# C rows of a selective scan: VectorE reads them from SBUF by a broadcast DMA instead of from PSUM

### What does this kernel compute?

```python
def step(h, inp):
    dt_t, B_t, C_t, u_t = inp
    dA = jnp.exp(dt_t[..., None] * A)
    h = dA * h + dt_t[..., None] * B_t[:, None, :] * u_t[..., None]
    y = jnp.einsum('bdn,bn->bd', h, C_t)
    return (h, y)
...
y = ys.swapaxes(0, 1) + xc * D_skip
y = y * jax.nn.silu(z)
```

### Which lines change?

VectorE's C rows are now loaded like GpSimd's: a DMA of SyncE's queue broadcasts a row of 375 numbers from DRAM to 128 partitions of SBUF, in a ring ccd of four rows of its own (18 such loads of 187.5 KB a turn beside the 14 of GpSimd and 8 of B). The one-hot weights, the split of C in two parts and TensorE's matmuls into cb are gone. The PSUM bank that cb had goes to pj, which has two banks now: a projection waits for the evacuation of the one before the last.

```diff
-    DA, CB = 4, 1
+    DA = 4
...
-        pick = m.sb("pick", [64, len(DVE_N), 128], F32R)
...
-        bc = m.sb("bc", [64, 2, L], F32R)
         bb = m.sb("bb", [128, 4, BN, H])
-        cc = m.sb("cc", [128, 4, H])
+        ccp, ccd = m.sb("ccp", [128, 4, H]), m.sb("ccd", [128, 4, H])
...
-        da, cb, py, pj = m.ps("da", (128, DA, 512)), m.ps("cb", (128, CB, 512)), m.ps("py"), m.ps("pj", (128, 512))
-
-        w_loaded, a_step, picks, taps = m.sem("w_loaded"), m.sem("a_step"), m.sem("picks"), m.sem("taps")
-        ident_made, pick_made, pads = m.sem("ident_made"), m.sem("pick_made"), m.sem("pads")
+        da, py, pj = m.ps("da", (128, DA, 512)), m.ps("py"), m.ps("pj")
...
-        def product_row(r):
-
-            return r // len(POOL_N) % 2, POOL_N[r % len(POOL_N)]
+        def product_row(own, r):
+
+            return r // len(own) % 2, own[r % len(own)]
 
         def c_slot(d, r):
 
             return (r + 2 * d) % 4
 
+        def c_landed(n, q, d, r):
+
+            return 4 * n * (q - d) + 16 * ((r + n * d) // 4) + 16
+
         def bank(n_parity):
-            return pj[:, 0:H]
+            return pj[:, n_parity, 0:H]
...
-            def load_c(e, r):
-
-                k, n = product_row(r)
-                s = c_slot(e, r % (NP // NG))
+            def load_c(e, r, own, dst, loaded):
+                r %= 2 * len(own)
+                k, n = product_row(own, r)
+                s = c_slot(e, r)
                 src = brow_s[e][D_STATE + n:D_STATE + n + 1, k * H:(k + 1) * H]
                 src = bass.AP(src.tensor, src.offset, [[0, 128]] + [list(x) for x in src.ap])
-                sp.dma_start(cc[:, s:s + 1], src).then_inc(c_loaded[s], 16)
+                sp.dma_start(dst[:, s:s + 1], src).then_inc(loaded[s], 16)
...
-                load_c(0, r)
+                load_c(0, r, DVE_N, ccd, cd_loaded)
+                load_c(0, r, POOL_N, ccp, cp_loaded)
...
-                def next_c(e, r):
+                def next_cp(e, r):
                     sp.wait_ge(hcp_ready, NP * q + NG * (r - 3))
-                    load_c(e, r % (NP // NG))
+                    load_c(e, r, POOL_N, ccp, cp_loaded)
+
+                def next_cd(e, r):
+                    sp.wait_ge(hcd_ready, ND * q + NG * (r - 3))
+                    load_c(e, r, DVE_N, ccd, cd_loaded)
...
-                def c_free(r):
-                    k, n = product_row(r - 4)
-                    return (r - 4) // len(POOL_N) * UNITS // 2 + 2 * n + 5
+                def c_free(own, r, late):
+                    k, n = product_row(own, r - 4)
+                    return (r - 4) // len(own) * UNITS // 2 + 2 * n + late
 
                 for r in range(4, NP // NG):
-                    events.append((c_free(r), lambda r=r: next_c(d, r)))
+                    events.append((c_free(POOL_N, r, 5), lambda r=r: next_cp(d, r)))
+                for r in range(4, ND // NG):
+                    events.append((c_free(DVE_N, r, 3), lambda r=r: next_cd(d, r)))
...
+                    for x in range(4):
+                        r, rd = NP // NG + x, ND // NG + x
+                        events.append((max(ROWS_AT + 1, c_free(DVE_N, rd, 3)), lambda rd=rd: next_cd(1 - d, rd)))
+                        events.append((max(ROWS_AT + 1, c_free(POOL_N, r, 5)), lambda r=r: next_cp(1 - d, r)))
...
-                if not (isinstance(n, int) and n < 1):
-                    pe.wait_ge(pj_read, n)
+                if not (isinstance(n, int) and n < 2):
+                    pe.wait_ge(pj_read, n - 1)
...
-                    last = nc.tensor.matmul(pj[0:X_ROWS, 0:H], w_x[:, e, c], u[:, e, c, g * H:(g + 1) * H],
+                    last = nc.tensor.matmul(pj[0:X_ROWS, par, 0:H], w_x[:, e, c], u[:, e, c, g * H:(g + 1) * H],
...
-                pe.wait_ge(bc_ready, 2 * q + 2)
-
-                def c_rows(r):
-
-
-                    k, n = r // len(DVE_N), r % len(DVE_N)
-                    if not (first and r < CB):
-                        pe.wait_ge(hcd_ready, ND * q + NG * (r - CB + 1))
-                    nc.tensor.matmul(cb[:, r % CB, 0:W], pick[:, n], bc[:, d, k * (L - W):k * (L - W) + W],
-                                     start=True, stop=True).then_inc(cb_ready, 1)
-
-                c_rows(0)
+
...
                         pe.wait_ge(hcd_ready, ND * q + x + 1)
-                        if c == NG - 1 and x // NG + 1 < ND // NG:
-                            c_rows(x // NG + 1)
                     nc.tensor.matmul(py[:, c, 0:H], ident[:], (hcp if by_pool(n) else hcd)[:, x % 4], start=False,
...
-                nc.scalar.activation(xp[:, g * H:(g + 1) * H], pj[0:X_ROWS, 0:H], ACT.Copy).then_inc(pj_read, 1)
+                nc.scalar.activation(xp[:, g * H:(g + 1) * H], pj[0:X_ROWS, par, 0:H], ACT.Copy).then_inc(pj_read, 1)
...
-                    at(45, lambda: act.wait_ge(bc_ready, 2 * f))
...
                     if c == 0:
-                        pool.wait_ge(c_loaded[s], 56 * (q - d) + 16 * ((x // NG + 14 * d) // 4) + 16)
+                        pool.wait_ge(cp_loaded[s], c_landed(NP // NG, q, d, x // NG))
...
                     pool.wait_ge(scanned, UNITS * q + j + 1)
-                    nc.gpsimd.tensor_tensor(hcp[:, x % 4], hs[:, n, c], cc[:, s], ALU.mult).then_inc(hcp_ready, 1)
+                    nc.gpsimd.tensor_tensor(hcp[:, x % 4], hs[:, n, c], ccp[:, s], ALU.mult).then_inc(hcp_ready, 1)
...
-            dve.wait_ge(pick_made, 3)
-            nc.vector.tensor_copy(pick[:], pick_f).then_inc(picks, 1)
...
-            def split_bc(f, e, read):
-
-                dve.wait_ge(pj_read, read)
-                if not (isinstance(f, int) and f < 2):
-                    dve.wait_ge(cb_ready, ND // NG * (f - 1))
-                nc.vector.tensor_copy(bc[:, e], xp[0:64]).then_inc(bc_ready, 1)
-                dve.wait_ge(bc_ready, 2 * f + 1)
-                nc.vector.tensor_tensor(bc[32:64, e], xp[32:64], bc[32:64, e], ALU.subtract).then_inc(bc_ready, 1)
...
-                    at(47, lambda: split_bc(f, e, uses(q) + XP[1] + 1))
...
                     k, n, c = unit(j)
                     x = product(j)
-                    r = x // NG
+                    s = c_slot(d, x // NG)
                     if c == 0:
-                        dve.wait_ge(cb_ready, ND // NG * q + r + 1)
+                        dve.wait_ge(cd_loaded[s], c_landed(ND // NG, q, d, x // NG))
                     if not (first and x < 4):
                         dve.wait_ge(summed, UNITS * q + freed(j, x))
                     dve.wait_ge(scanned, UNITS * q + j + 1)
-                    nc.vector.tensor_tensor(hcd[:, x % 4], hs[:, n, c], cb[:, r % CB, k:k + H], ALU.mult).then_inc(hcd_ready, 1)
+                    nc.vector.tensor_tensor(hcd[:, x % 4], hs[:, n, c], ccd[:, s], ALU.mult).then_inc(hcd_ready, 1)
```

More of the change, by code:

```diff
@@ L337, in stage_mamba @@
     X_ROWS = 96
-    W = H + 1
     ROWS_AT = 50
-    DA, CB = 4, 1
+    DA = 4
     POOL_N = tuple(range(1, D_STATE - 2, 2))
@@ L373, in stage_mamba @@
         ost = m.sb("ost", [D, 2, H])
-        pick_f = hs[0:64].rearrange("p n c t -> p (n c t)")[:, 0:len(DVE_N) * 128].rearrange("p (n m) -> p n m", m=128)
-        da, cb, py, pj = m.ps("da", (128, DA, 512)), m.ps("cb", (128, CB, 512)), m.ps("py"), m.ps("pj", (128, 512))
-        w_loaded, a_step, picks, taps = m.sem("w_loaded"), m.sem("a_step"), m.sem("picks"), m.sem("taps")
-        ident_made, pick_made, pads = m.sem("ident_made"), m.sem("pick_made"), m.sem("pads")
+        da, py, pj = m.ps("da", (128, DA, 512)), m.ps("py"), m.ps("pj")
+        w_loaded, a_step, taps = m.sem("w_loaded"), m.sem("a_step"), m.sem("taps")
+        ident_made, pads = m.sem("ident_made"), m.sem("pads")
         x_loaded = [m.sem(f"x_loaded{d}") for d in range(2)]
         b_loaded = [m.sem(f"b_loaded{g}") for g in range(4)]
-        c_loaded = [m.sem(f"c_loaded{r}") for r in range(4)]
+        cp_loaded = [m.sem(f"cp_loaded{r}") for r in range(4)]
+        cd_loaded = [m.sem(f"cd_loaded{r}") for r in range(4)]
         brow_stored, skip_made = m.sem("brow_stored"), m.sem("skip_made")
         pj_done, pj_read = m.sem("pj_done"), m.sem("pj_read")
-        silu_done, bc_ready, soft_step = m.sem("silu_done"), m.sem("bc_ready"), m.sem("soft_step")
+        silu_done, soft_step = m.sem("silu_done"), m.sem("soft_step")
         dt_ready, du_ready = m.sem("dt_ready"), m.sem("du_ready")
-        da_ready, dbu_ready, scanned, cb_ready = m.sem("da_ready"), m.sem("dbu_ready"), m.sem("scanned"), m.sem("cb_ready")
+        da_ready, dbu_ready, scanned = m.sem("da_ready"), m.sem("dbu_ready"), m.sem("scanned")
         hcd_ready, hcp_ready = m.sem("hcd_ready"), m.sem("hcp_ready")
@@ L529, in turn @@
                         events.append((max(ROWS_AT + 1, (g - 3) * BN * NG), lambda g=g: next_b(1 - d, g, max(ROWS_AT + 1, (g - 3) * BN * NG))))
-                    for r in range(NP // NG, NP // NG + 4):
-                        events.append((max(ROWS_AT + 1, c_free(r)), lambda r=r: next_c(1 - d, r)))
```

(14 more changed lines are left out.)

### What did one profiled run look like?

The page is one execution under the profiler, slowest core; times in us unless marked ns, Lnnn a source line. Parts: engine busy times, 40 slices in busy tenths (PEclk is TensorE's granted clock), DMA queues, the critical chain, the costliest instruction groups (busy, mean ns, idle before and its releaser), DMA issues. The chain is left out here.

```text
span 4581.1 us, 57198 instructions
## 1 busy us (share of the span) xinstructions
PE 3052.9 (67%) x13196; PEld 2099.5 (46%) x13196; DVE 2997.2 (65%) x6463; ACT 2162.9 (47%) x4259; POOL 2859.6 (62%) x3277
## 2 busy tenths in 40 slices
PE   3288888888889884123704899999899993021780
PEld 1134444444444442122601787778778783011770
DVE  4468888988888896422621778777878884221662
ACT  1155555555555552002501777777777782001550
POOL 2168898988888894106504877877877852146440
PEclk6588999989998996556955999999999996555995
DMA  9234443444434442254631000000000001262763
GB/s 149 76 96 111 100 107 94 112 99 105 103 93 110 105 105 65 74 180 141 203 81 50 1 11 5 9 11 5 11 9 9 4 8 35 90 200 63 231 226 88
DMA packets 318708, 386.56 MB, mean 84 GB/s; under 512 B 29091, under 2 KB 285124, under 8 KB 308436
## 3 DMA queue, kind: packets, MB, share of 16 engines
q1 hardware_dynamic: 239308, 293.55, 25.1%
q10 hardware_dynamic: 61640, 68.25, 4.6%
q0 software_dynamic: 17472, 21.66, 1.6%
HBM read 285.07 MB, written 98.22 MB: 84 GB/s over the span
## 5 line engine op out<-in xcount | busy, mean ns | idle before, releaser
L808 POOL TENSOR_TENSOR mb_dbu<-mb_du,mb_bb 128x375 f32<-128x375 f32 x1024 | 943.4, 942 | 134.6 <-DVE mb_du L847 70.4
L759 ACT ACTIVATE mb_da<-mb_dt,mb_a_neg 128x375 f32<-128x375 f32 x1024 | 559.3, 569 | 340.3 <-DVE mb_hs L894 293.7
L2053 POOL TENSOR_TENSOR at_pr<-at_pr,at_gs 125x750 f32<-125x750 f32 x384 | 551.8, 1437 | 30.3
L649 PE MATMUL mb_py<-mb_hcd,mb_ident 128*128 128x375 f32 x1152 | 527.4, 545 | 31.7 <-DVE mb_hcd L886 31.6
L894 DVE TENSOR_TENSOR_SCAN mb_hs<-mb_da,mb_hs,mb_dbu 128x375 f32<-128x375 f32 x512 | 488.0, 984 | 11.1 <-ACT mb_da L759 6.2
L894 DVE TENSOR_TENSOR_SCAN mb_hs<-mb_da,mb_dbu 128x375 f32<-128x375 f32 x512 | 455.4, 924 | 57.9 <-ACT mb_da L759 26.9
L794 POOL TENSOR_TENSOR mb_hcp<-mb_hs,mb_cc 128x375 f32<-128x375 f32 x448 | 424.0, 946 | 76.9 <-DVE mb_hs L894 69.9
L1972 DVE TENSOR_REDUCE at_mx<-at_sc 125x1 f32<-125x750 f32 x384 | 357.8, 932 | 156.7 <-PE at_sc L1758 156.1
L1964 DVE TENSOR_TENSOR at_plo<-at_pt,at_phi 125x375 fp32r<-125x375 f32 x768 | 384.3, 541 | 71.5 <-ACT at_phi L1859 65.4
L886 DVE TENSOR_TENSOR mb_hcd<-mb_hs,mb_cb 128x375 f32<-128x375 f32 x576 | 302.0, 526 | 115.8 <-PE mb_cb L632 115.6
L1770 PE MATMUL at_pt<-at_ident,at_pr 125*125 125x125 f32 x2304 | 357.0, 290 | 29.1 <-DVE at_plo L1964 15.4
(11 more groups left out here) (230 smaller groups left out, 6520.6 us busy)
## 6 DMA issues: line engine op xcount, KB each, us to landing
mb_bb<-brow SPq DMA_DIRECT2D x128, 750.0 KB, 5.6
f_wb<-wsc SPq DMA_DIRECT2D x62, 1028.0 KB, 5.5
mb_cc<-brow SPq DMA_DIRECT2D x224, 187.5 KB, 3.3
wsc<-f_ws ACTq DMA_DIRECT2D x16, 1024.0 KB, 7.2
f_xg<-xs SPq DMA_DIRECT2D x62, 193.5 KB, 5.5
n_h<-h SPq DMA_DIRECT2D x24, 375.0 KB
h<-n_h ACTq DMA_DIRECT2D x24, 375.0 KB
xT<-n_xT ACTq DMA_DIRECT2D x24, 375.0 KB
```

Of the source, the lines that this page charges most:

```text
L649: nc.tensor.matmul(py[:, c, 0:H], ident[:], (hcp if by_pool(n) else hcd)[:, x % 4], start=False, stop=(at_j % (UNITS // 2) >= UNITS // 2 - ...
L759: nc.scalar.activation(da[:, j % DA, 0:H], dt[:, d, c, k * H:(k + 1) * H], ACT.Exp, scale=a_neg[:, d, c, n:n + 1]).then_inc(da_ready, 1)
L808: nc.gpsimd.tensor_tensor(dbu[:, j % 4], du[:, d, c, k * H:(k + 1) * H], bb[:, g % 4, n % BN], ALU.mult).then_inc(dbu_ready, 1)
L2053: nc.gpsimd.tensor_tensor(pr[:, u % 3], pr[:, u % 3], gs[:, c:c + 1].to_broadcast([T, L]), ALU.mult).then_inc(scaled, 1)
```

### What were the times without the change?

| | us |
|---|---|
| median of three executions | 4576.62 (4573.45 to 4577.3) |
| profiled execution, time | 4582.78 |
| its span | 4581.1 |
| the Mamba stage between 250 and 1700 us: DVE / POOL / PE / ACT busy, of 1450 us | 1251.15 / 1273.40 / 1263.24 / 795.04 |
| granted TensorE clock there; DMA share; GB/s | 0.93; 0.43; 104 |

### What was expected?

VectorE and GpSimd together were taken to bound the stage. GpSimd's 83 + 15 us plus 3 to 6 idle made turns 101 to 104 us instead of 94; sixteen times +8.5 gave +136: 4712 us, 8 in 10 between 4620 and 4800.

### Did it help?

Change in run time: +1.7%.

| | us |
|---|---|
| before, median of four | 4576.96 (4573.45 to 4580.97) |
| after, median of four | 4656.96 (4653.21 to 4659.02) |
| ratio | 1.0174, 95% interval 1.0156 to 1.0191 |
| profiled execution after: time, span | 4653.21, 4651.5 |

The account below looks back on a forecast made before the run.

Parts of the forecast that it names:

- The main cause: In the turns: VectorE's hcd, now with two SBUF inputs, and GpSimd's products exclude each other; slower overall at chance 0.84.
- The term for GpSimd: Each hcd holds GpSimd about 0.42 us, half of du's length, 36 times a turn: 15 us on top of 83.
- The 3 to 6 us of idle time: GpSimd's idle time a turn that the coupling leaves, added to its 98 us of work to make 101 to 104.
- VectorE's share: VectorE waits about half a GpSimd product, 0.4 us, 36 times a turn: 14 us, so 81 - 3 + 14 = 92.
- The second projection bank: The second PSUM bank for projections lies off the path, like TensorE's lighter load; no gain was counted.
- The loads: The new loads, 3.4 MB a turn beside 9.8 MB, should still fit behind a DMA share of 0.43.
- the exclusion: VectorE's two-SBUF-input product and GpSimd's products hold each other up: 15 us a turn for GpSimd, 14 for VectorE.

### Why the forecast had the direction right and the size too large

**The main cause is as forecast.** With C in SBUF, VectorE's product of the scan's result and C has two SBUF inputs, and then it and GpSimd's products, which read SBUF too, keep each other waiting. VectorE's product (hcd) went from 526 to 841 ns on average, GpSimd's B product (dbu) from 942 to 1058 and its C product (hcp) from 946 to 1045. The page after has them so:

```profile
L792 POOL TENSOR_TENSOR mb_dbu<-mb_du,mb_bb 128x375 f32<-128x375 f32 x1024 | 1062.1, 1058 | 118.9 <-DMA mb_bb<-brow 45.8
...
L856 DVE TENSOR_TENSOR mb_hcd<-mb_hs,mb_ccd 128x375 f32<-128x375 f32 x576 | 483.1, 841 | 1.8 <-DMA mb_ccd<-brow 1.8
L778 POOL TENSOR_TENSOR mb_hcp<-mb_hs,mb_ccp 128x375 f32<-128x375 f32 x448 | 468.3, 1045 | 16.5 <-DVE mb_hs L864 15.1
```

The proof is one operand: in a version of the new kernel with a single projection bank, reading a PSUM bank in place of the SBUF row, with all loads kept, took the time from 4672 to 4516 us; in the kernel before, reading a fixed SBUF tile in place of the PSUM bank took it from 4585 to 4697. The Trainium skill, page "SBUF — State Buffer", section "Who interferes with whom", says that a VectorE instruction with two SBUF inputs contends with a GpSimd one that reads SBUF, and that one with at most one SBUF input, outside the modes that use both ports, does not. These traces agree: under a running GpSimd product, the VectorE product took 0.94 us with two SBUF inputs and 0.52 to 0.53 with one.

**The term for GpSimd was sized too large.** Before, a VectorE product of 750 elements with two SBUF inputs (du) went with a GpSimd product of 1.68 us. The forecast took half of the delay that it saw there, 0.42 us, as what each of 36 VectorE products a turn costs GpSimd: 15 us. Measured, GpSimd lost 64 x 0.116 + 28 x 0.099 = 10.2 us a turn, 0.28 us for each VectorE product. It is not that the two seldom meet: 550 GpSimd products, for 576 of VectorE's, started during a VectorE product or up to 0.04 us ahead of one that took its usual 0.52 us. But they took 1.24 us on average against 0.94 for the others, 0.3 us more and not 0.42. The held ones ended 0.70 to 0.84 us after VectorE's, though undisturbed ones mostly last 0.84 to 0.98, so about 0.14 us of their run passes while they are held. The 3 to 6 us of idle time a turn that were allowed for GpSimd fit. From the first scan to the last it was busy 93.6 us of a turn of 99.1 and idle 5.6 (1497.45 of 1586.30 us), against 83.3 and 9.8 before (1333.64 of 1490.20). So the turn became 99.1 us instead of 101 to 104, and from 93.1 that is +6.0: 10.2 more of work and 4.2 less of idle time.

**VectorE's share came near, in part by luck.** It was to wait 0.4 us for each of 36 products, 14 us a turn; it waited 0.315 us on average, 11.3 us. But 352 of the 576 products were held, by 0.52 us each, and the other 224 took their usual 0.52 us. So both the number of holds and the length of one were off, in opposite directions.

**The second projection bank is not off the path everywhere.** The forecast gave it nothing. In the turns that holds: with one bank or two a turn takes 99.0 or 99.1 us. In the prologue, the work ahead of the first scan, it does not. Before, TensorE stopped after each projection until ScalarE had evacuated the only bank; after, the projections follow each other, and the first scan starts at 257.6 us instead of 272.6. The single-bank version of the new kernel starts it at 276.0. Timeline before (one of several such rows, with 0.66 us of waiting for ScalarE), then after:

```profile
232.39 2.79 PE L560 MATMUL mb_pj<-mb_xs,mb_w_tap 128*128 128x375 f32 x8 [0.66 <-ACT mb_xcv L668]
```

```profile
224.61 11.35 PE L569 MATMUL mb_pj<-mb_xs,mb_w_tap 128*128 128x375 f32 x29
```

**The sum as measured.** 16 turns of +6.0 us are +96, the prologue gives 15 back, and +81 are left, where the medians differ by 80 (and the two profiled executions by 70, as the part behind the stage came out 10.8 us shorter in the later one, for no reason that the change gives). The forecast's +136 was 16 times +8.5 and no prologue.

**What the outcome is made of.** With one projection bank, without TensorE's refill of the PSUM bank cb with C rows and the waits for it, without the loads, and with C from a constant PSUM bank, the kernel took 4495 us, 90 below the kernel before: that is what the refill and the split of C had cost. The loads take 21.5 of it back, and the exclusion takes 156, which makes the +87 of the single-bank version.

**The loads are not free.** The forecast let them cost nothing, and they are about a quarter of that +87. With C from the constant bank, six pauses of VectorE at the return of the loop took 37.0 us with the loads and 19.4 without; in the change itself they went from 22.7 to 34.4. Each of these pauses ends 2.0 to 2.1 us after a packet of 8192 bytes begins on the DMA queue for instructions. With the loads that packet begins 3.9 to 4.7 us into the pause, without them 0.3 to 2.2, each time with the DMA engines over 80% busy in the 2 us before it. That it waits behind the loads is thus likely, and not tried by a run of its own. GpSimd also waited 21.3 us for the store of the next sequence's rows, against 0.2 without the loads, and how much of that reaches the time stays open. The Trainium skill, page "SBUF — State Buffer", section "Who interferes with whom", also says that "DMA never contends with a compute engine". The lengths of VectorE's instructions agree: with the loads and without them its product took 519 ns, its scans 925 and 984. GpSimd's products were slightly longer with the loads, 942 against 933 ns and 971 against 945, and no run tells why.

**TensorE's clock probably did not decide it.** The granted clock fell from 0.93 to 0.87 in the stage, while TensorE's matmuls that add up VectorE's products waited 217.4 us for them where they had waited 31.6 (its matmuls into cb, which are gone, had waited another 47.5). VectorE and GpSimd, which bound the stage, waited for TensorE 0.5 and 2.2 us in all. With C back in PSUM and TensorE's work left as small as in the new kernel, the clock was 0.92 and the kernel faster. So the lower clock most likely followed the waiting; no run changed the clock alone.

### What carries over to other kernels?

Before an operand is moved from PSUM to SBUF to spare TensorE or a wait, count the SBUF inputs of the VectorE instruction that reads it, and ask whether GpSimd is busy reading SBUF at that time: here the second SBUF input cost 112 us (in the kernel before) to 156 us (in the new kernel with one projection bank) of some 1500, more than the 90 us that the wait for TensorE and its preparation had cost. The sign of it is an instruction that itself grows (526 to 841 ns here) with no idle time ahead of it, so a list of waits does not show it. Price such a hold by the measured growth of both engines' instructions, and do not add it to a wait that it hides.

### What did the runs show of the hardware?

- The exclusion costs the two sides differently. A held VectorE product ends 0.40 to 0.41 us after GpSimd's and takes 0.52 us longer than an undisturbed one; a held GpSimd product takes only about 0.3 us longer.
- The one that starts first does not always go first: 88 VectorE products that started up to 0.04 us after a GpSimd product took their usual 0.52 us, and the GpSimd product took 1.29.
- At the return of the loop VectorE pauses until 2.0 to 2.1 us after an 8192-byte packet of the instruction queue begins. The pauses are 2.1 to 4.2 us in the kernels without the added loads and 5.2 to 6.7 in those with them.
- A wait in front of an instruction and a hold inside it overlap: with the SBUF operand in the kernel before, the wait for cb fell from 115.6 to 41.4 us.
